# Layer 2's cell state by one scan per half, with f as a sigmoid and a new order of gates

### What does this kernel compute?

```python
def rnn_step(prev_h, xw):            # xw = x @ Wx + b
    next_h = tanh(prev_h @ Wh + xw)
def lstm_step(prev_h, prev_c, xz):   # xz = x @ Wx + b
    ai, af, ao, ag = split(xz + prev_h @ Wh, 4)
    next_c = sigmoid(af) * prev_c + sigmoid(ai) * tanh(ag)
    next_h = sigmoid(ao) * tanh(next_c)
x = x + rnn(x, cond)
x = x + lstm(x, cond)
```

### What does the change do?

- The previous c stays in `sums_c`, and f's product with it, for both halves at once, is one operation (`make_fc`), made from a sigmoid of f.
- Each half's c is one `tensor_tensor_scan` over four terms a column: state = (state + addend) * factor, with (0, 0) that resets, (1, 1), (tanh of i, tanh of g), and (f * c, 1). The terms and the separate kept copy of c are gone.
- TensorE makes f of both halves first, then i and g of the first half, then of the second, then o of one half after the other. ScalarE and the puts of the input sums follow that order: three gate activations before o where there were two, three puts where there were two.

```diff
-HALF0, HALF1 = "ifg", "ifgoo"
-IFG = 3
-IFG0, IFG1, OUT0, OUT1 = range(4)
-BLOCKS = (IFG, IFG, 1, 1)
-FIRST = (0, IFG, 2 * IFG, 2 * IFG + 1)
-GATE_RUNS = ((0, 2, 0.5), (2, 3, 1.0), (3, 5, 0.5), (5, 6, 1.0), (6, 8, 0.5))
-G_BLOCKS = (2, 5)
+ORDER = ("f0", "f1", "i0", "g0", "i1", "g1", "o0", "o1")
+FORGET, IG0, IG1, OUT0, OUT1 = range(5)
+BLOCKS = (2, 2, 2, 1, 1)
+FIRST = (0, 2, 4, 6, 7)
+GATE_RUNS = ((0, 3, 0.5), (3, 4, 1.0), (4, 5, 0.5), (5, 6, 1.0), (6, 8, 0.5))
+G_BLOCKS = (3, 5)
+ADDENDS, FACTORS = range(2)
+RESET, ONE, INPUT, KEEP = range(4)
+TERMS = 4
 SUM_SCALE = 0.25
 SPLITS = 3
 RING = 2
 LEAD = 2 * PHASES
-EARLY = 7
+EARLY = 2
...
-        gates = [sbuf(f"gates{k}", [128, IFG + 1, BATCH]) for k in range(HALVES)]
+        forget = sbuf("forget", [128, HALVES, BATCH])
+        rows = sbuf("rows", [128, HALVES, 2, BATCH, TERMS])
+        sums_c = sbuf("sums_c", [128, HALVES, BATCH, TERMS])
...
-        banks = [psum(f"bank{k}") for k in range(HALVES)]
-        new_c = [banks[k][:, 0:BATCH] for k in range(HALVES)]
-        tanh_c = [banks[k][:, 64:64 + BATCH] for k in range(HALVES)]
+        new_c = [sums_c[:, k, :, TERMS - 1] for k in range(HALVES)]
+        tanh_c = [psum("tanh_c0")[:, 0:BATCH], sbuf("tanh_c1", [128, BATCH])[:]]
...
+            act.wait_ge(idle_zeroed, 1)
+            nc.scalar.activation(forget[:, 0], idle[:, 0:BATCH], SIGMOID)
...
-            def gate_tanh(k, t):
-                act.wait_ge(gate_sums_ready[k], t + 1)
-                nc.scalar.activation(gates[k][:, 0:IFG], gate_acc[:, IFG0 + k, 0:IFG * BATCH], TANH, scale=SUM_SCALE) \
-                    .then_inc(gates_ready[k], 1)
+            def gate(bank):
+                return gate_acc[:, bank, 0:2 * BATCH].rearrange("q (n c) -> q n c", c=BATCH)
+            def forget_gate(t):
+                act.wait_ge(f_sums_ready, t + 1)
+                nc.scalar.activation(forget[:], gate(FORGET), SIGMOID, scale=2 * SUM_SCALE).then_inc(f_ready, 1)
+            def ig_tanh(k, t):
+                act.wait_ge(ig_sums_ready[k], t + 1)
+                nc.scalar.activation(rows[:, k, :, :, INPUT], gate(IG0 + k), TANH, scale=SUM_SCALE)                     .then_inc(ig_ready[k], 1)
...
-                gate_tanh(0, t)
-                gate_tanh(1, t)
+                forget_gate(t)
+                ig_tanh(0, t)
+                ig_tanh(1, t)
                 out_tanh(0, t)
                 c_tanh(0, t)
...
+            nc.vector.memset(sums_c[:], 0.0).then_inc(c_zeroed, 1)
+            nc.vector.memset(rows[:, :, :, :, RESET], 0.0).then_inc(c_zeroed, 1)
+            nc.vector.memset(rows[:, :, :, :, ONE], 1.0).then_inc(c_zeroed, 1)
+            nc.vector.memset(rows[:, :, FACTORS, :, KEEP], 1.0).then_inc(c_zeroed, 1)
...
-            def put_ifg(t):
+            def put_f_ig0(t):
                 dve.wait_ge(x_sums_ready, t // PHASES * PHASES + PHASES)
-                put(slice(IFG0, IFG0 + HALVES), 0, IFG, t)
+                put(slice(FORGET, IG0 + 1), FIRST[FORGET], 2, t)
+            def put_ig1(t):
+                put(slice(IG1, IG1 + 1), FIRST[IG1], 2, t)
             def put_o(t):
                 dve.wait_ge(o_ready, t)
-                put(slice(OUT0, OUT0 + HALVES), IFG * HALVES, 1, t).then_inc(o_put, 1)
-            def make_terms(k, t):
-                dve.wait_ge(gates_ready[k], t + 1)
-                if t > 0:
-                    dve.wait_ge(c_kept[k], t)
-                nc.vector.scalar_tensor_tensor(out=terms[k][:], in0=gates[k][:, 0:2], scalar=1.0,
-                                               in1=gates[k][:, 2:4],
-                                               op0=ALU.add, op1=ALU.mult).then_inc(terms_ready[k], 1)
-            def update(k, out):
-                return nc.vector.scalar_tensor_tensor(out=out, in0=terms[k][:, 1], scalar=0.5,
-                                                      in1=terms[k][:, 0], op0=ALU.mult, op1=ALU.add)
+                put(slice(OUT0, OUT0 + HALVES), FIRST[OUT0], 1, t).then_inc(o_put, 1)
+            def make_fc(t):
+                dve.wait_ge(f_ready, t + 1)
+                for k in range(HALVES):
+                    dve.wait_ge(c_ready[k], t)
+                nc.vector.tensor_tensor(rows[:, :, ADDENDS, :, KEEP], forget[:], sums_c[:, :, :, TERMS - 1], ALU.mult) \
+                    .then_inc(fc_ready, 1)
             def make_c(k, t):
-                dve.wait_ge(terms_ready[k], t + 1)
-                update(k, new_c[k]).then_inc(c_ready[k], 1)
+                dve.wait_ge(ig_ready[k], t + 1)
+                if k == 0:
+                    dve.wait_ge(fc_ready, t + 1)
+                nc.vector.tensor_tensor_scan(sums_c[:, k].rearrange("q c n -> q (c n)"),
+                                             rows[:, k, ADDENDS].rearrange("q c n -> q (c n)"),
+                                             rows[:, k, FACTORS].rearrange("q c n -> q (c n)"), 0.0,
+                                             ALU.add, ALU.mult).then_inc(c_ready[k], 1)
...
-                    put_ifg(0)
+                    put_f_ig0(0)
+                    put_ig1(0)
...
-                make_terms(0, t)
+                make_fc(t)
                 make_c(0, t)
-                make_terms(1, t)
                 if t + 1 < T:
-                    put_ifg(t + 1)
+                    put_f_ig0(t + 1)
                 make_c(1, t)
+                if t + 1 < T:
+                    put_ig1(t + 1)
                 make_h(0, t)
                 if t + 1 < T:
                     put_o(t + 1)
                 make_h(1, t)
                 rnn_turn(t + LEAD)
-                for k in range(HALVES):
-                    update(k, gates[k][:, IFG]).then_inc(c_kept[k], 1)
...
-                lstm_products(p, 0, IFG0, 0, IFG)
-                lstm_product(p, 0, IFG1, 0)
-                lstm_product(p, 0, IFG1, 1, range(EARLY - TILES))
+                lstm_products(p, 0, FORGET, 0, 2)
+                lstm_product(p, 0, IG0, 0)
+                lstm_product(p, 0, IG0, 1, range(EARLY))
                 pe.wait_ge(lstm_h_ready[1], n)
-                lstm_products(p, 1, IFG0, 0, IFG).then_inc(gate_sums_ready[0], 1)
-                lstm_product(p, 0, IFG1, 1, range(EARLY - TILES, TILES))
-                lstm_product(p, 0, IFG1, 2)
-                lstm_products(p, 1, IFG1, 0, IFG).then_inc(gate_sums_ready[1], 1)
+                lstm_products(p, 1, FORGET, 0, 2).then_inc(f_sums_ready, 1)
+                lstm_product(p, 0, IG0, 1, range(EARLY, TILES))
+                lstm_products(p, 1, IG0, 0, 2).then_inc(ig_sums_ready[0], 1)
+                lstm_products(p, 0, IG1, 0, 2)
+                lstm_products(p, 1, IG1, 0, 2).then_inc(ig_sums_ready[1], 1)
                 for half in range(HALVES):
                     lstm_product(p, 0, OUT0 + half, 0)
-                for half in range(HALVES):
                     lstm_product(p, 1, OUT0 + half, 0).then_inc(o_sums_ready[half], 1)
```

More of the change, by code:

```diff
@@ L35, in two_layer_program @@
     TANH = mybir.ActivationFunctionType.Tanh
+    SIGMOID = mybir.ActivationFunctionType.Sigmoid
     COPY = mybir.ActivationFunctionType.Copy
@@ L72, in two_layer_program @@
         x_sums = sbuf("x_sums", [128, GATES * F])
-        gates = [sbuf(f"gates{k}", [128, IFG + 1, BATCH]) for k in range(HALVES)]
+        forget = sbuf("forget", [128, HALVES, BATCH])
+        rows = sbuf("rows", [128, HALVES, 2, BATCH, TERMS])
+        sums_c = sbuf("sums_c", [128, HALVES, BATCH, TERMS])
         tanh_o = sbuf("tanh_o", [128, HALVES, BATCH])
-        terms = [sbuf(f"terms{k}", [128, 2, BATCH]) for k in range(HALVES)]
         y_down = sbuf("y_down", [128, RING, HALVES, LANES])
@@ L126, in sems @@
             return [sem(f"{name}{k}") for k in range(HALVES)]
-        gate_sums_ready = sems("gate_sums_ready")
+        f_sums_ready = sem("f_sums_ready")
+        ig_sums_ready = sems("ig_sums_ready")
         o_sums_ready = sems("o_sums_ready")
         o_ready = sem("o_ready")
-        gates_ready = sems("gates_ready")
-        terms_ready = sems("terms_ready")
+        f_ready = sem("f_ready")
+        ig_ready = sems("ig_ready")
+        fc_ready = sem("fc_ready")
         c_ready = sems("c_ready")
-        c_kept = sems("c_kept")
         tanh_c_ready = sems("tanh_c_ready")
@@ L278, in _ @@
                 nc.vector.memset(ones[LANES * n:LANES * n + 1], 1.0).then_inc(ones_ready, 1)
-            for k in range(HALVES):
-                nc.vector.memset(gates[k][:, IFG:], 0.0).then_inc(c_zeroed, 1)
+            nc.vector.memset(sums_c[:], 0.0).then_inc(c_zeroed, 1)
+            nc.vector.memset(rows[:, :, :, :, RESET], 0.0).then_inc(c_zeroed, 1)
+            nc.vector.memset(rows[:, :, :, :, ONE], 1.0).then_inc(c_zeroed, 1)
+            nc.vector.memset(rows[:, :, FACTORS, :, KEEP], 1.0).then_inc(c_zeroed, 1)
             for r in range(RING):
@@ L558, in by_tile @@
         w = w.reshape(*w.shape[:-1], GATES, TILES, HALVES, LANES)
-        order = [("ifog".index(gate), 0) for gate in HALF0]
```

(4 more changed lines are left out.)

### Where does the old version spend its time?

How to read it: one execution, slowest core, us unless ns; L and a number is a source line. 1 busy time by engine, 2 the same in 40 slices (tenths; PEclk the granted TensorE clock), 3 DMA queues, 4 the chain that set the end, 5 groups by cost and what they waited for, 6 DMA issues and landing times.

```text
span 500.0 us, 86502 instructions
## 1 busy us (share of the span) xinstructions
PE 468.5 (94%) x39380; PEld 403.0 (81%) x39380; DVE 386.4 (77%) x3180; ACT 289.8 (58%) x1810; POOL 54.6 (11%) x261
## 2 busy tenths in 40 slices
PE   7489999999999999999999999999999999999997
PEld 3478888888788888888888888888888888888886
DVE  4248888878878888887887888788777888878776
ACT  3236666666556666666655666666665666566664
POOL 1001111111011111111101111101111111110100
PEclk9759999999999999999999999999999999999999
DMA  8200000000000000000000000000000000000000
GB/s 292 99 10 11 16 18 11 14 16 15 11 17 16 9 17 17 12 14 16 17 9 17 16 11 16 16 14 11 17 16 10 16 16 12 14 17 14 11 17 11
DMA packets 29324, 11.61 MB, mean 23 GB/s; under 512 B 28368, under 2 KB 28624, under 8 KB 28880
## 3 DMA queue, kind: packets, MB, share of 16 engines
q1 hardware_dynamic: 28824, 11.06, 8.3%
q10 hardware_dynamic: 440, 0.01, 0.1%
HBM read 6.86 MB, written 2.10 MB: 18 GB/s over the span
## 4 chain that ended last, share of the span: by engine, by line
PE 82%; DVE 8%; issue 4%; ACT 3%; DMA 3%; ACTq 0%; POOL 0%; SPq 0%; DVEq 0%
PE gate_acc L465 56%; PE rnn_acc L426 15%; PE x_acc L426 11%; ACT gates L248 3%; DVE terms L334 3%; DVE gate_acc L316 2%; DMA x_mm<-x 1%; DMA lstm_b<-lstm_b_dram 1%; DVE lstm_h L348 1%; DVE bank L339 1%; DVE rnn_turned L293 1%; ACT rnn_h L242 0%; ACT bank L257 0%; DVE gates L339 0%; POOL x L208 0%
## 5 line engine op out<-in xcount | busy, mean ns | idle before, releaser
L465 PEld LDWEIGHTS gate_acc<-lstm_h,lstm_wh 128*32 128x32 f32 x32768 | 310.9, 111 | 77.5 <-DVE lstm_h L348 65.6
L465 PE MATMUL gate_acc<-lstm_h,lstm_wh 128*32 128x8 f32 x32768 | 333.2, 179 | 23.7 <-DVE lstm_h L348 16.4
L334 DVE SCALAR_TENSOR_TENSOR terms<-gates 128x16 f32<-128x16 f32 x512 | 89.7, 175 | 77.7 <-ACT gates L248 71.3
L248 ACT ACTIVATE gates<-gate_acc 128x24 f32<-128x24 f32 x512 | 97.4, 190 | 65.7 <-PE gate_acc L465 12.8
L426 PE MATMUL rnn_acc<-rnn_wh,rnn_h 128*8 128x64 f32 (+3 forms) x4224 | 112.4, 224 | 3.2 <-ACT rnn_h L242 3.1
L239 ACT ACTIVATE rnn_h<-rnn_turned 128x16 f32<-128x16 f32 x256 | 55.3, 216 | 103.3 <-DVE rnn_turned L293 102.9
L316 DVE TENSOR_TENSOR gate_acc<-x_sums,lstm_b 128x48 f32<-128x48 f32 (+1 forms) x512 | 100.2, 196 | 2.4 <-ACT tanh_o L253 1.6
L208 POOL TENSOR_TENSOR x<-x_down,rnn_h 128x16 f32<-128x16 f32 x256 | 54.1, 221 | 428.1 <-DVE y_down L356 213.2
L339 DVE SCALAR_TENSOR_TENSOR bank<-terms 128x8 f32<-128x8 f32 x512 | 89.1, 174 | 8.9
L253 ACT ACTIVATE tanh_o<-gate_acc 128x8 f32<-128x8 f32 x512 | 89.5, 175 | 11.1 <-PE gate_acc L465 1.6
L257 ACT ACTIVATE bank<-bank 128x8 f32<-128x8 f32 x512 | 83.0, 162 | 17.1 <-DVE bank L339 1.7
(11 more groups left out here) (29 smaller groups left out, 31.6 us busy)
## 6 DMA issues: line engine op xcount, KB each, us to landing
x_mm<-x_dram SPq DMA_DIRECT2D x65, 32.0 KB, 1.7
x_mm<-x SPq DMA_DIRECT2D x64, 32.0 KB, 1.8
y_dram<-y_down SPq DMA_DIRECT2D x64, 32.0 KB, 1.5
x_down<-x_dram SPq DMA_DIRECT2D x1, 1888.0 KB, 7.8
lstm_wx<-lstm_wx_dram SPq DMA_DIRECT2D x1, 1024.0 KB, 6.4
lstm_wh<-lstm_wh_dram SPq DMA_DIRECT2D x1, 1024.0 KB, 8.3
rnn_wx<-rnn_wx_dram SPq DMA_DIRECT2D x1, 256.0 KB, 2.9
rnn_wh<-rnn_wh_dram SPq DMA_DIRECT2D x1, 256.0 KB, 3.1
```

What stands on the lines that cost most here:

```text
L248: nc.scalar.activation(gates[k][:, 0:IFG], gate_acc[:, IFG0 + k, 0:IFG * BATCH], TANH, scale=SUM_SCALE) \
L334: nc.vector.scalar_tensor_tensor(out=terms[k][:], in0=gates[k][:, 0:2], scalar=1.0, in1=gates[k][:, 2:4], op0=ALU.add, op1=ALU.mult).then_ ...
L465: last = nc.tensor.matmul(gate_acc[LANES * j:LANES * j + LANES, b, BATCH * i:BATCH * i + BATCH], lstm_wh[:, k, j, LANES * n:LANES * n + LA ...
```

### How long did it take before?

| | before |
|---|---|
| time, median of 3 | 500.68 us (500.17 to 503.41) |
| the profiled execution: its time, its span | 501.76 us, 500.0 us |
| PE busy | 468.5 us (94%) |
| DVE busy | 386.4 us (77%) |
| ACT busy | 289.8 us (58%) |
| chain that ended last | PE 82%, DVE 8%, issue 4%, ACT 3%, DMA 3% |

### What did the forecast say?

The prediction took the recurrence through h's first half as the bound: 0.17 us saved, 0.03 to 0.05 back, net 0.13 us a step. Not every step could use it: 0.24 us per four steps, 15 us over 64 groups, 485 us, range 473 to 500.

### Did it help?

The kernel now needs 1.9% more time.

| | before | after |
|---|---|---|
| time, median | 502.05 us (500.17 to 503.48) | 511.26 us (509.61 to 513.16) |
| ratio, 95% interval | | 1.0187 (1.0131 to 1.0244) |
| the profiled execution: its time, its span | 501.76 us, 500.0 us | 511.5 us, 509.7 us |
| from one step's LSTM products to the next's, median over the trace | 1.82 us | 1.85 us |

The account below looks back on a forecast made before the run.

Parts of the forecast that it names:

- the first half's chain: From h's first half through products, gate tanh, c and tanh(c) to the next h: net 0.13 us a step less.
- the term that was put at nothing: Start of the first half's scan after its gates' tanh: f * c made earlier, so no delay was counted.
- The recurrence bounds the kernel: Time step between starts of LSTM products: 1.82 to 1.86 us, 256 of them some 470 of the 500 us.
- The terms cost 0.21 us and fall away from the chain: VectorE operation before c in the first half: one dependent operation of 0.21 us is taken off.
- The scan starts where the terms did: First half's scan on VectorE: starts at the terms' old place, f * c made while i and g products run.
- The scan at 0.21 us for 32 elements: Scan that makes c on VectorE: estimated at 0.21 us against 0.17, over 32 elements where c had 8.
- The earlier wait for the second half of h and the later sums: TensorE: wait after 3.5 products instead of 4.75, first i and g sums after 8 instead of 7.75; 0.03 to 0.05 us back.
- The path from c to h: From c through tanh(c) to the next h: listed in the chain, with no change in time priced.
- Steps with the LSTM's input cannot go under TensorE's streaming: Two steps in four, with layer 2's input products: TensorE work fills 1.82 us, so they gain about 0.01 us each.
- The strongest way to slower: Scan of say 0.40 us twice a step on VectorE delays both halves by 0.06 us: 515 us; chance of slower 0.14.

### Why was the prediction wrong?

The forecast was 485 us, and the kernel went from 502.05 to 511.26 us, a ratio of 1.0187 (1.0131 to 1.0244).

**The main cause.** The change takes a dependent VectorE operation of 0.21 us out of the chain of either half of h, and what it brings in its place takes as long or longer: a step takes 1.85 us (median) where it took 1.82. The largest part is that f * c, which was to be ready early, is ready last. The first half's scan starts 0.32 us after its gates' tanh where the terms started 0.22 us after it, and the second half's scan starts on VectorE when the first one ends (within 3 ns in 245 of 256 steps). And with f * c out of the way the kernel is still not faster, because the second half of h has a loop of its own that takes 1.83 us. What came back, from the starts in the two timelines:

- First half, 0.10 us: c now waits for f * c, which ends 0.02 us after the tanh of i and g (median), and that wait stands in a semaphore instruction of its own, which is 0.07 us of the 0.10. A second wait put ahead of c in the kernel before, nothing else, took it from 503.01 to 520.22 us, and the gap from terms to c from 0.21 to 0.28 us.
- Second half, 0.10 us: TensorE waits for the second half of h after 3.5 products of the first half instead of 4.75, so more products stand behind that wait; from h to the end of the second half's gates it is 1.13 us where it was 1.03. Moving only this wait in the kernel before took it from 502.98 to 519.86 us, with 0.075 us more on this link.
- Both: c to tanh(c) is 0.26 us with the scan where it was 0.21, and tanh(c) to h 0.22 and 0.24 us where it was 0.19. tanh(c) now reads SBUF and, for the second half, also writes it (0.19 and 0.22 us an operation, 0.16 in PSUM); no run changed this place alone.
- First half, 0.06 us: its gates come 0.84 us after the products' start where it was 0.78. TensorE's stall at the wait for the second half is 0.04 us of this.
- In 51 of 256 steps f * c took 0.06 us longer beside a GpSimd addition, and the step with it: 3 us of the 9.

The runs do not add up term by term, because a loop that gets shorter than the other gives nothing. With the scan taking the f * c of the step before, it started 0.09 us earlier after its gates, and the kernel took 506.32 us, of which 3 us by its trace were waits for an input DMA that the changed kernel hardly has (0.2 us). With only the order of the two waits swapped it took 504.71 us. The median step was 1.837 us in both. In the first of these two, the second half's loop took 1.83 us with no slack in any link. With the swap and half a product more ahead of TensorE's wait it was 501.14 us, a ratio of 0.997 (0.9944 to 0.9996) to the kernel before: about even.

**Step by step:**

- Which steps failed. The prediction put the first half's chain at 0.13 us a step less; its links sum to 0.02 us more. Of these 0.15 us, 0.10 are the start of the scan, the term that was put at nothing, 0.03 the longer tanh(c), and the rest small misses on the scan and the gates. And it summed no other chain, which is the second failed step: without that 0.10 us the kernel still did not get faster than before.
- "The recurrence bounds the kernel": right, but it was followed through the first half of h alone. The other half's loop was open to be read: h written 0.09 us after the products start, its products, the gates of the second half, and h again 1.83 us later.
- The terms cost 0.21 us and fall away from the chain: right. With the scan undone alone the kernel took 542.27 us, so the scan brings 31 us where everything else is as changed.
- "The scan starts where the terms did": wrong by 0.10 us. The rows before could not show f * c, but they had what an estimate takes: f's sums after 5.5 products, an activation of 0.19 us and a VectorE operation of 0.17 us reach as far as the gates of i and g. f * c ends 0.02 us after the tanh of i and g: it was not made ahead at all.
- The scan at 0.21 us for 32 elements: 0.22 to 0.23, nearly right. The Trainium skill, "DVE: opcode table, instruction layouts, handler registers and perf-mode slots" (Datapath and trigger behaviour), says that this scan runs at half throughput; the trace agrees as far as it goes, 0.05 us more than the 8-element operation for 24 elements more.
- The earlier wait for the second half of h and the later sums were priced at 0.03 to 0.05 us together, in front of the first half's gates. For those it is about right (0.06). From the second half of h to its own gates it was 0.10 us, and that was not in the sum at all; 0.075 us of it came with the earlier wait moved alone.
- The path from c to h was taken over as it was. But tanh(c) is 0.03 to 0.06 us longer. The Trainium skill, "ScalarE: Activation LUTs" (Step-by-step: what each stage is for), says that ScalarE writes to PSUM faster than to SBUF, which the trace agrees with: 0.19 us into PSUM and 0.22 into SBUF, from the same kind of source.
- Steps with the LSTM's input cannot go under TensorE's streaming: right, and it bound more than was said. In the run without the wait for f * c, the products began 0.432 us (median) after those matmuls in either such step, with h ready 0.11 us before (0.05 us where nothing else holds). That floor rises with the stall for the second half, since the stall lies within the block: from the products' start to the RNN's matmuls it is 1.19 us after and 1.15 before.
- The strongest way to slower was named as a long scan with VectorE in the way, 515 us. The time came near, but the scan took 0.23 us and not 0.40. VectorE was in the way in another place, with the first half's scan ahead of the second half's, and that cost 0.02 us.

### What carries over to other kernels?

When two halves are staggered so that one's chain hides the other's, follow both around a whole step before pricing a change, and the mixed paths too, through the order of each engine. Every chain closes in the step's time; what sets the step is one in which no link has slack, and if both are without it, only what shortens both counts. A value "made ahead" is ahead only if the rows of its own chain end before the operation that takes it would start. And keep the last-arriving wait from standing alone: it cost 0.07 us a step here, and a swap of two wait lines was worth 6 to 8 us, about 3 of them by luck, since it also moved f * c away from a GpSimd addition.

### What did the runs show of the hardware that was not expected?

- An operation with two waits carries one, and the other is a semaphore instruction before it. In the traces it is the wait written last that stands alone. Where that one is met long before, it costs nothing (the terms of the kernel before start 0.03 us after the gates' end). Where it is not, the operation starts 0.10 us after that producer's end instead of 0.03 to 0.04, as it did in three arrangements: c behind the terms, the scan behind f * c, and, with the waits swapped, the scan behind the tanh of i and g, even with f * c ending 0.02 us after that tanh.
- f * c took 0.24 to 0.26 us instead of 0.19 in 51 of 256 steps, in each of them with a GpSimd addition begun 6 to 28 ns before it. Where the addition had begun 0.1 us before, or at most 4 ns before, it took 0.19:

```profile
300.44 0.22 POOL L217 TENSOR_TENSOR x<-x_down,rnn_h 128x16 f32<-128x16 f32 x1 [1.71 <-DMA x_mm<-x]
300.45 0.26 DVE L360 TENSOR_TENSOR rows<-forget,sums_c 128x16 f32<-128x16 f32 x1 [0.37 <-ACT forget L263]
...
302.26 0.22 POOL L217 TENSOR_TENSOR x<-x_down,rnn_h 128x16 f32<-128x16 f32 x1 [1.59 <-ACT rnn_h L251]
...
302.36 0.19 DVE L360 TENSOR_TENSOR rows<-forget,sums_c 128x16 f32<-128x16 f32 x1 [0.44 <-ACT forget L263]
```

These are the steps of one kind in four, which took 1.905 us where the others took 1.85. With the waits swapped this happened in 1 of 256 steps, which is about 3 us of that run's gain. The Trainium skill, "SBUF — State Buffer" (SBUF: two separate sides), has VectorE with two SBUF inputs and GpSimd exclude each other on a shared port, the later one waiting for the whole of the other's instruction; the measurement differs, with 0.06 us lost beside an addition of 0.22 us, and nothing where it began 0.1 us before.
